# One written-out order for the layer 0 loop, and no dummy matmuls at its first turn

### What does this kernel compute?

```python
xn = layernorm(x)                                   # x: 2048 x 128
# recurrence: h_t = lambda * h_(t-1) + B_norm x_t, y = Re(C h) + D x
s = recurrence(xn)
# attention, 16 heads of 8, all 2048 keys
attn = softmax((q @ k.T) / sqrt(8)) @ v
# experts
gate = softmax(xn @ W_gate + b_gate)
top_g, top_i = top_k(gate, 2)
moe = sum over e of combine[e] * (xn @ W_experts[e] + b_experts[e])
x = x + s * silu(attn + moe)
# layer 1: local and global attention with 16 heads of 64, and an MLP of 512
```

### Which lines change?

The loop's order was made of one string `LOOP` repeated for seven pairs, another for the last, and a table `EXTRA` that put further jobs at numbered steps. It is now one string `ORDER`, read once. The string has a line for each pair. The pairs differ: pair 0 begins with `SSDSGAD` where it had, after an initial group, S and G and then the tokens `DSGA...`. Further letters place the recurrence's input matmuls (u, v), the gate's logits (l), the transposed choice (m), the experts (e), the recurrence's output (y), the steps of the choice on VectorE (x), the scaling of `decay` on ScalarE (d), the gate's exponentials (g), the scan (r) and the early part of the gate (z). `WARM` goes from 4 to 0, so the four dummy matmuls of 512 columns on either side of the turn of pair 0 are gone.

```diff
-LOOP = "SDSGASSDASDSAGSSDASDSAGSSDASDSAGADSSTO"
-LAST_LOOP = "SSASSAO" + "SSA" * (SPP - 2)
-EXTRA = {}
-for _s, _job in [(6, ("u", -1, 0)), (9, ("u", 0, 0)), (12, ("u", 1, 0)), (15, ("u", 2, 0)), (18, ("u", 3, 0)),
-                 (30, ("logits", 0, 0)), (40, ("combT", 0, 0)),
-                 (NSTEP - 8, ("moe", 0, 0)), (NSTEP - 7, ("moe", 1, 0)), (NSTEP - 6, ("moe", 2, 0)),
-                 (NSTEP - 4, ("y", 0, 0)), (NSTEP - 3, ("y", 1, 0)), (NSTEP - 2, ("y", 2, 0))]:
-    EXTRA.setdefault(_s, []).append(_job)
+ORDER = ("SSDSGADSuSDSGASDSADSSGADSSuDAGDSSADSTGDSA"
+         "SDSGASSDASDSAGSSDADSGSADSSAvDASSGTSSDA"
+         "SDAGSuSDSuDASSGADSSASDGASSlDSASSDAGSADTOSD"
+         "SGSASDSADSASGSDSADSASGDSSADSgSGAOODSSTxAxD"
+         "SSGADSSxAdDxSdSGOASxDSASDASGSDSAxSSDAGSTSDAx"
+         "SSDAxGSSASxDAmSOSDSAGSDASSDGSADSSddADGTSDSA"
+         "SDSGASDSADdSASGDSSADSASSGDSASASTSSeOrA"
+         "SSASSeASASOSSAySSAySSeyASzSASSAAO")
...
-    exps = steps = 0
     job("turn", 0, 0)
-    group()
-    for p in range(NP0):
-        for token in LOOP if p < NP0 - 1 else LAST_LOOP:
...
-                if p == 0 and exps in (1, 3):
-                    group()
...
-                if KPS * (steps + 1) <= exps:
-                    loop.append(("values", steps))
-                    steps += 1
...
+    for token in ORDER:
+        if token == "S":
+            loop.append(("scores", nth("S")))
+        elif token == "A":
+            loop.append(("values", nth("A")))
+        elif token in "DG":
+            for of in groups.pop(0):
+                job(*of)
+        elif token == "T":
+            job("turn", nth("t") + 1, 0)
+        elif token == "O":
+            job("out", nth("o"), 0)
...
-        WARM = 4
+        WARM = 0
...
```

More of the change, by code:

```diff
@@ L121, in group, with nth @@
                 job(*of)
-    exps = steps = 0
+    seen = {token: 0 for token in "SAuxdeytor"}
+    def nth(token):
+        seen[token] += 1
+        return seen[token] - 1
     job("turn", 0, 0)
-    group()
-    for p in range(NP0):
-        for token in LOOP if p < NP0 - 1 else LAST_LOOP:
[L128 to L133, removed]
-                if p == 0 and exps in (1, 3):
-                    group()
-            elif token == "A":
-                if KPS * (steps + 1) <= exps:
-                    loop.append(("values", steps))
-                    steps += 1
[L140 to L152, removed]
+    for token in ORDER:
[10 more added lines that the diff above has]
+            job("out", nth("o"), 0)
+        elif token == "v":
+            job("u", -1, 0)
+        elif token == "u":
+            job("u", nth("u"), 0)
+        elif token == "l":
+            job("logits", 0, 0)
+        elif token == "m":
+            job("combT", 0, 0)
+        elif token == "e":
+            job("moe", nth("e"), 0)
+        elif token == "y":
+            job("y", nth("y"), 0)
+        elif token == "x":
+            loop.append(("choice", nth("x")))
+        elif token == "d":
+            loop.append(("decay", nth("d")))
+        else:
+            loop.append(({"g": "gexp", "r": "recurrence", "z": "early"}[token], 0))
+    assert not groups and seen["S"] == KPS * NSTEP and seen["A"] == NSTEP and seen["o"] == NP0
     return jobs, pre, loop
@@ L537, in layer0_sync @@
                     load_k(p, slice(0, S), part, k_loaded[p])
-            sp.wait_ge(ring_copied, drains(job_index("u", NC - 1)))
+            sp.wait_ge(ring_copied, NC + 1)
             for g in range(2):
@@ L674, in layer0_gpsimd @@
             pool.tensor_scalar(D_diag[:, :], ident[:, :], D_col[:, 0:1], None, ALU.mult).then_inc(signs_done, 1)
-            pool.wait_ge(ring_copied, drains(job_index("u", NC - 1)))
+            pool.wait_ge(ring_copied, NC + 1)
             pool.wait_ge(swapped, 2 * 16)
@@ L807, in exponential @@
                 s = e // KPS
[L808 to L812, removed]
                 act.wait_ge(scores_ready, e + 1)
@@ L816, in exponential, with scale_decay, gate_exponentials @@
                 act.activation(probs[:, e % NPROBS, :, :], exp_ps[e % 2], ACT.Exp, scale=SC0).then_inc(probs_ready, 1)
-                if e == KPS * GEXP_AT:
-                    act.wait_ge(gexp_in, 1)
-                    act.activation(gates[:, :, :], logits[:, :, :], ACT.Exp).then_inc(gexp_done, 1)
+            def scale_decay(k):
+                act.wait_ge(keep_loaded, 16)
+                cols = cols_of(k if k < NC else -1)
+                act.activation(decay[:, cols], decay[:, cols], ACT.Identity, scale=r_col[:, 0:1]).then_inc(decay_done, 1)
+            def gate_exponentials():
+                act.wait_ge(gexp_in, 1)
+                act.activation(gates[:, :, :], logits[:, :, :], ACT.Exp).then_inc(gexp_done, 1)
             for what, n in LOOP_ORDER:
@@ L830, in layer0_scalar @@
                         drain_out(n // SPP)
-                elif JOBS[n][0] == "u":
+                elif what == "decay":
+                    scale_decay(n)
+                elif what == "gexp":
+                    gate_exponentials()
+                elif what == "job" and JOBS[n][0] == "u":
                     drain_u(n)
-                elif JOBS[n][0] == "turn":
+                elif what == "job" and JOBS[n][0] == "turn":
                     copy_rows(n)
@@ L980, in fill_ring @@
                 elif kind == "u":
-                    if p < 0:
-                        pe.wait_ge(rec_loaded, 3 * 16)
+                    pe.wait_ge(rec_loaded, 3 * 16)
                     mm = pe.matmul(ring(j)[:, 0:GLOB if p < 0 else CH], BT[:, :], xT[:, cols_of(p)], start=True, stop=True)
@@ L1063, in layer0_tensor @@
                     values(n)
-                else:
+                elif what == "job":
                     fill_ring(n)
@@ L1245, in scan, with drain_job @@
                                            state[:, S - 1:S] if n == 1 else 0.0, ALU.mult, ALU.add).then_inc(scan_done, 1)
[L1247 to L1254, removed]
+            def drain_job(j):
+                kind, p, at = JOBS[j]
                 if j == 0 or drained_by(j) == "act":
-                    continue
+                    return
                 if kind in ("scan", "turn", "turn_left", "y", "logits", "combT", "moe"):
@@ L1278, in layer0_vector @@
                     dve.tensor_copy(qop[0:SHIFT, p, 0:LEFT], ring(j)[0:SHIFT, 0:LEFT]).then_inc(ring_drained, 1)
-                    if p == NP0 - 1:
-                        scan()
                 elif kind == "logits":
@@ L1298, in layer0_vector @@
                     dve.tensor_copy(y_sb[:, p, :], ring(j)[:, 0:D]).then_inc(ring_drained, 1)
[L1299 to L1304, removed]
                 else:
@@ L1316, in layer0_vector @@
                     dve.wait_ge(ring_drained, drains(j))
+            for j in range(PRE):
+                drain_job(j)
+            for what, n in LOOP_ORDER:
+                if what == "job":
+                    drain_job(n)
+                elif what == "choice":
+                    if n < CHOICES:
+                        choose_experts(n)
+                    else:
+                        apply_choice()
+                elif what == "recurrence":
+                    scan()
+                elif what == "early":
+                    dve.wait_ge(ring_drained, max(drains(job_index(kind, QT - 1)) for kind in ("moe", "y")))
+                    z_part(slice(0, EARLY), 0)
+                    dve.wait_ge(xres_loaded, 4 * 16)
+                    x1_part(slice(0, EARLY), 0)
             z_part(slice(EARLY, D), 1)
```

### Where does the old version spend its time?

The page is one execution under the profiler, slowest core; times in us unless marked ns, Lnnn a source line. Parts: engine busy times, 40 slices in busy tenths (PEclk is TensorE's granted clock), DMA queues, the critical chain, the costliest instruction groups (busy, mean ns, idle before and its releaser), DMA issues.

```text
span 254.4 us, 5006 instructions; the slowest of 8 cores (247.9 to 254.4 us)
## 1 busy us (share of the span) xinstructions
PE 224.1 (88%) x1791; PEld 106.5 (42%) x1791; DVE 171.6 (67%) x450; ACT 150.6 (59%) x291; POOL 104.5 (41%) x174
## 2 busy tenths in 40 slices
PE   6499758787799999999889999999987979999994
PEld 6264323111132242424323343285456546555683
DVE  3987554845467968999899999591266325686632
ACT  4357356433458588796986869734643476656620
POOL 5148888999999100796000046011000014233420
PEclk9859999855579999999999999999999999999999
DMA  5942566652000006998000620000000000000000
GB/s 133 186 55 45 115 141 115 106 88 37 0 3 0 0 4 153 255 229 265 16 3 2 143 107 3 0 5 0 3 0 3 0 0 0 0 3 1 4 0 21
DMA packets 11926, 14.26 MB, mean 56 GB/s; under 512 B 2573, under 2 KB 10302, under 8 KB 11390
## 3 DMA queue, kind: packets, MB, share of 16 engines
q1 hardware_dynamic: 10546, 13.05, 23.3%
q10 hardware_dynamic: 1356, 0.90, 1.3%
HBM read 8.21 MB, written 0.40 MB: 34 GB/s over the span
## 4 chain that ended last, share of the span: by engine, by line
PE 69%; ACT 11%; DVE 11%; issue 5%; DMA 3%; SPq 0%; DVEq 0%; ACTq 0%
PE ps L1033 14%; PE ps L1021 8%; PE ps L888 7%; ACT probs L816 6%; PE ps L1511 4%; DVE tile_max L1164 3%; PE ps L884 3%; PE ps L1484 3%; PE ps L1495 3%; PE ps L968 3%; DMA x_sb<-x_in 3%; PE ps L999 2%; PE ps L1459 2%; PE ps L922 2%; PE ps L983 2%
## 5 line engine op out<-in xcount | busy, mean ns | idle before, releaser
L816 ACT ACTIVATE probs<-ps 128x656 f32<-128x656 f32 x128 | 85.2, 720 | 38.9 <-PE ps L1021 38.6
L1164 DVE TENSOR_REDUCE tile_max<-ps 128x1 f32<-128x512 f32 x140 | 88.7, 685 | 17.3 <-PE ps L888 11.5
L1033 PE MATMUL ps<-probs,arena 128*9 128x328 f32 x512 | 50.8, 470 | 4.9 <-ACT probs L816 4.9
L1021 PE MATMUL ps<-qop,arena 64*128 64x328 bf16 x256 | 37.5, 322 | 3.3 <-ACT probs L816 1.4
L1426 POOL TENSOR_TENSOR rot_x<-rot_x,rinv 128x408 f32<-128x408 f32 x16 | 13.9, 867 | 57.5 <-DVE rinv L1652 57.4
L888 PE MATMUL ps<-arena,qop 64*128 64x512 bf16 x128 | 26.3, 406 | 5.4 <-DVE tile_max L1164 2.3
L1021 PEld LDWEIGHTS ps<-qop,arena 64*128 64x128 bf16 x256 | 11.1, 96 | 32.4 <-ACT probs L816 21.5
L1582 ACT ACTIVATE rot_x<-rot_x,nmax 128x204 f32<-128x204 f32 x32 | 14.7, 459 | 13.1 <-DVE nmax L1646 13.1
L687 POOL TENSOR_TENSOR partsK<-partsK,xqT 128x1024 f32<-128x1024 f32 x3 | 7.0, 2365 | 31.3 <-DMA partsK<-gate_rows 31.3
L1033 PEld LDWEIGHTS ps<-probs,arena 128*9 128x9 f32 x512 | 7.8, 89 | 24.3 <-ACT probs L816 12.8
L1646 DVE CUSTOM_DVE_ANT_0 rot_x<-ps,masks 128x204 f32<-128x204 f32 x32 | 10.6, 368 | 5.9 <-PE ps L1484 4.8
(11 more groups left out here) (214 smaller groups left out, 375.8 us busy)
## 6 DMA issues: line engine op xcount, KB each, us to landing
arena<-partsK SPq DMA_DIRECT2D x42, 64.0 KB, 2.4
wqkv_sb<-wqkv_in SPq DMA_DIRECT2D x1, 1536.0 KB, 12.3
partsK<-gate_rows SPq DMA_DIRECT2D x1, 1536.0 KB, 9.5
w_in<-rot_x SPq DMA_DIRECT2D x2, 528.0 KB, 5.5
x_sb<-keep_in SPq DMA_DIRECT2D x1, 1056.0 KB, 10.2
x_sb<-x_in SPq DMA_DIRECT2D x4, 256.0 KB, 6.9
arena<-ones SPq DMA_DIRECT2D x2, 512.0 KB, 11.2
we_sb<-we_in SPq DMA_DIRECT2D x1, 512.0 KB
```

The costliest lines, as they stand in the source:

```text
L816: act.activation(probs[:, e % NPROBS, :, :], exp_ps[e % 2], ACT.Exp, scale=SC0).then_inc(probs_ready, 1)
L1021: mm = pe.matmul(exp_ps[e % 2][:, g, :], kop[rows, p, P * kt:P * (kt + 1)], qop[rows, p, :], start=True, stop=True)
L1033: mm = pe.matmul(av_ps[32 * j:32 * j + SUM, :], vst[:, KPS * kk + i, 2 * p + g, :], probs[:, (2 * s + i) % NPROBS, g, :], start=(kk == 0), ...
L1164: dve.tensor_reduce(to, ring(j), AX.X, ALU.max).then_inc(ring_drained, 1)
```

### What were the times without the change?

| | |
|---|---|
| median of 3 runs | 256.98 us (256.43 to 257.76) |
| the profiled execution | 256.26 us |
| its span, slowest core (core 2) | 254.4 us |
| spans of the cores | 247.9 to 254.4 us |
| PE busy | 224.1 us (88%) |
| DVE busy | 171.6 us (67%) |
| ACT busy | 150.6 us (59%) |
| loop of layer 0 on core 2 | about 44.7 to 187.4 us |

### What did the forecast say?

TensorE was taken to set the loop's pace but to wait in pair 0. The sum was 257.0 - 4 - 1 - 0.3 = 251.7 us, and about 1 us for a shorter low stretch gave 250.7, between 246 and 255.5.

### Faster or slower?

Faster: a run takes 3.9% less time than it did.

The changed kernel takes 246.93 us (median of 4 runs, 246.71 to 247.01), against 256.71 us for the kernel before in the same comparison. The ratio is 0.961, with a 95% interval of 0.958 to 0.965. It is 9.8 us faster, where 250.7 us was forecast.

What follows compares the result with a forecast made beforehand.

Steps and rivals of the forecast that it cites:

- the main mechanism: Pair 0: TensorE waits for exponentials it has just fed; a third S and a group before the A remove these waits.
- the waits on the slow cores: Pair 0 on cores whose clock drops: bound more by matmuls, so the gain is smaller, nearer 4 us.
- a shorter stretch at 1.2 GHz: Slow cores: a TensorE that stops less may leave the low clock sooner, about 1 us.
- 5 us back on a core at full clock: Pair 0 on core 1, which keeps its clock: 5 of the 5.8 us of waits for exponentials come back.
- The spread of the other jobs: Turns, and decay and choice work spread over the pairs: about 1 us of gain, an estimate without a row.
- The dummies: Turn of pair 0: dropping the dummy matmuls gains at most about 0.3 us, as the next matmul also waits for `qop`.
- the strongest way to a slower kernel: Around the turn without eight dummies: every core drops earlier, stays low through more of pairs 0 and 1; 258.2 us, slower 0.09.

### Why the forecast of the gain held, and where its terms were off

The forecast was 250.7 us (246 to 255.5) and faster; measured were 246.93 us against 256.71. The direction and the main mechanism were right. The gain was larger than forecast by 3.8 us, one term was far too small and another had the wrong sign.

**The main cause is the distance between the scores and the values of pair 0.** In the old order a values group, the matmuls that use two blocks of exponentials, stood in pair 0 right behind the second of the two score groups that feed them. Later pairs ran one step behind, because one values group was passed over at the end of pair 0. On a core at full clock TensorE stood 5.8 us in six waits for these exponentials. In the new line a third score group and two groups of maxima stand before the first values group. With only the seven values groups of pair 0 placed one score group later, the kernel before took 249.33 us instead of 256.62. With only these put back close to their scores, the changed kernel took 254.03 us instead of 246.93, with 5.1 us of that wait on one core. So the distance is worth about 7 us, from either side.

**The mis-sized term is the clock.** The forecast took 4 us for the waits on the slow cores and about 1 us for a shorter stretch at 1.2 GHz. With only the values moved, the cores that keep their clock in the loop took about 3 us less (244.6, 245.0 and 246.0 us instead of 247.9 and 248.4) and the slowest core 6.9 us less (247.5 instead of 254.4 us). So the waits gave about 3 us and the clock almost 4, as the low stretch in the loop shrank from 24 us to about 3.7 us. The forecast of 5 us back on a core at full clock was also too high: the wait for exponentials fell by 4.6 us, but the wait for VectorE's maxima grew by 1.0 us. Before the change the core that keeps its clock ended after 247.9 us and one that drops after 254.4 us; after it these are 241.3 and 243.0 us, with a low stretch of about 7 us. The slowest core, with 245.0 us, has a second stretch of 3.7 us behind the loop, which the forecast did not have. The Trainium skill, in "TensorE: Matmul & The Clock Gate", section "Part 1: The HAM clock gate", says that the throttled state is the default and that activity releases it. The traces fit this: on core 2 of the changed kernel the full clock is back after 7 us, around which TensorE was busy for 7.19 of 8 us, and on core 2 of the kernel before, where it stopped for 4.3 of 24 us, only after 24 us.

**The spread of the other jobs was put in the wrong place.** The forecast gave it about 1 us, for the turns and for the decay and choice work spread over the pairs, without a row for it. Pairs 1 to 7 are indeed worth about 1 us (245.63 us with only pair 0 in the new order, 244.59 us with all of it, both with the dummies). Which of their jobs gives it was not run, so the size came out and the reason stays open. But about 4 us more lie in pair 0 (249.33 to 245.63 us), for which the sum had nothing. The old order put three groups of maxima into the start of pair 0 beyond those of its string, and TensorE waited 2.7 us for VectorE there once the values no longer held it up. The new line starts with scores, spreads the maxima, and fills gaps with two of the recurrence's input matmuls: idle in pair 0 falls from 4.6 to 1.9 us, and no core drops its clock in the loop. The groups of maxima and the recurrence's inputs were not run apart, so how these 4 us divide between them stays open.

**The dummies had the wrong sign.** The forecast counted their removal as a gain of up to 0.3 us, read from one row: the next matmul starts 0.97 us after the first dummy of the second set. That row shows only the time they fill, and not what TensorE's stop at the turn does to the clock without them. Their removal is a loss of about 2.3 us in the new order: with them back the changed kernel takes 244.59 us, and no core falls to 1.2 GHz in the loop, while without them seven of eight do near 44 us. In the old order their removal alone costs about 1 us (ratio 1.004, with 27 us at 1.2 GHz on every core). The forecast had named this as the strongest way to a slower kernel. Half of it happened: the cores drop earlier, but in the new order they are back after about 7 us.

In sum, the order gives 12.0 us, about 7 of them by the distance in pair 0, 4 by the other places in pair 0 and 1 by pairs 1 to 7. These parts are differences of successive runs and so add up by construction. The dropped dummies take 2.3 us back, which leaves 9.7 us against the 9.8 measured. The forecast had 6 us for the order, half of what it gave, and 0.3 us of gain for the dummies. These two errors have opposite signs, so part of the nearness of the forecast is luck.

### What carries over to other kernels?

When one engine walks a fixed order, check the first pass of a loop by itself: a distance between producer and consumer that the steady state has can be missing there, as it was here. Read the stops on a core that keeps its clock, then see how many cores lose it and for how long, since a stop near the start can cost more through the clock than by its own length. Change the order and the dummy work in separate runs: here one hid a loss inside the gain of the other.

### What did the runs show of the hardware that was not expected?

Eight dummy matmuls (1.02 and 1.04 us for the two sets of four) around the first turn decide whether the clock falls there. Without them 31 of 32 cores, in the profiled executions of four orders, fall to 1.2 GHz between 43 and 47.25 us. With them, in four kernels, none falls before 47.5 us, and in the two kernels whose pair 0 has the new line none falls in the loop. What that is worth depends on the order: 2.3 us in the changed kernel, about 1 us in the kernel before. With the old maxima at the start of pair 0 and only the values moved, the time shows no clear difference (249.33 us with them, 250.41 us without, with overlapping intervals).

The low clock cost about a quarter of its stretch. Core 2 of the kernel before ran some 24 us at 1.2 GHz and ended 6.5 us after core 1. The Trainium skill, in "TensorE: Matmul & The Clock Gate", section "Terms", gives the penalty as about the throttled time times one minus the clock's share; by that page's formula an estimate would be 12 us. The traces do not agree with it here. The loop on core 2:

```profile
45.25:187.40 142.15, 131.33 (x1191) 47.36 (x1189) 106.16 (x201) 95.97 (x155) 61.12 (x51) 0.92 0.26 63
```

Against core 1 (135.76 us, of which 123.15 busy) its TensorE was busy for 8.2 us longer, but it stopped for 1.8 us less (10.8 against 12.6 us). It did not work through the whole low stretch either: it stopped for 4.3 of 24 us there. So slower matmuls took up time in which it would else have waited.

Cores of one program did not lose the clock alike. In the kernel before two of eight kept it throughout the loop, three dropped near 48.5 us, and the other three later or in pieces.
